# A graph-attention network's middle layer: straight code, and TensorE's work in pairs of units

**Profile.** One profiled execution on the slowest core, in us unless ns is written; L12 is line 12 of the kernel. 1 busy time (PEld: TensorE's weight loads), 2 busy tenths in 40 slices (PEclk: granted clock), 3 DMA queues, 4 the chain that ended last, 5 costly groups with the idle time before them and its releaser, 6 DMA issues.

```text
span 3263.9 us, 56684 instructions
## 1 busy us (share of the span) xinstructions
PE 3139.7 (96%) x18528; PEld 1547.4 (47%) x18528; DVE 2656.6 (81%) x5102; ACT 1696.8 (52%) x3155; POOL 1673.7 (51%) x919
## 2 busy tenths in 40 slices
PE   7999999998999999999999799999999999999997
PEld 3444444435555555555555444444444444444442
DVE  5899999997766667666676389999999999999998
ACT  3444454446666666656665345444445454444443
POOL 3566666663333333333333246666666666666665
PEclk9999999999999999999999899999999999999999
DMA  3233323331011001110000323233333333233331
GB/s 122 107 130 129 129 106 123 119 129 43 33 43 55 32 33 33 43 55 32 33 33 31 119 88 130 109 124 129 129 122 124 132 123 130 108 124 129 129 113 68
DMA packets 117814, 303.89 MB, mean 93 GB/s; under 512 B 7008, under 2 KB 91360, under 8 KB 99232
## 3 DMA queue, kind: packets, MB, share of 16 engines
q1 hardware_dynamic: 114464, 296.63, 24.8%
q10 hardware_dynamic: 3200, 5.60, 0.5%
HBM read 250.70 MB, written 51.51 MB: 93 GB/s over the span
## 4 chain that ended last, share of the span: by engine, by line
PE 88%; DVE 5%; issue 3%; ACT 2%; DMA 1%; POOL 0%; DVEq 0%; SPq 0%; ACTq 0%; POOLq 0%
PE bank L534 23%; PE bank L564 15%; PE bank L567 15%; PE bank L672 7%; PE bank L684 5%; PE bank L705 5%; PE bank L693 4%; PE bank L665 4%; PE bank L715 4%; PE bank L589 2%; DVE wts L1132 2%; PE bank L527 2%; PE bank L540 2%; PE bank L544 1%; ACT hb L801 1%
## 5 line engine op out<-in xcount | busy, mean ns | idle before, releaser
L1132 DVE SCALAR_TENSOR_TENSOR wts<-vb,ucol,bank 128x512 f32<-128x512 f32 x2304 | 1528.3, 738 | 109.9 <-PE bank L567 91.5
L534 PE MATMUL bank<-wcat,hnT 128*128 128x384 f32 x2304 | 798.9, 494 | 3.3 <-ACT hnT L797 3.3
L564 PE MATMUL bank<-wts,negm 128*32 128x512 f32 x4608 | 674.6, 597 | 15.9 <-DVE wts L1132 15.7
L567 PE MATMUL bank<-wts,negm 128*3 128x512 f32 x4608 | 669.8, 594 | 0.0
L1461 POOL TENSOR_SCALAR hn<-zb,rinv 128x512 f32<-128x512 f32 x384 | 266.7, 696 | 654.4 <-DVE rinv L1262 384.6
L534 PEld LDWEIGHTS bank<-wcat,hnT 128*128 128x128 f32 x2304 | 420.2, 190 | 368.1 <-issue 82.9
L1270 DVE COPY wts<-bank 128x512 f32<-128x512 f32 x384 | 260.2, 678 | 171.7 <-PE bank L693 171.3
L1385 POOL TENSOR_TENSOR o<-o,rcp 128x1536 f32<-128x1536 f32 x46 | 128.0, 2782 | 485.7 <-ACT o L837 485.7
L991 ACT ACTIVATE zb<-accT,nmax 128x512 f32<-128x512 f32 x384 | 275.8, 718 | 148.7 <-DVE nmax L1254 134.4
L801 ACT ACTIVATE hb<-bank 128x384 f32<-128x384 f32 x192 | 94.4, 491 | 430.4 <-PE bank L534 430.4
L1254 DVE CUSTOM_DVE_ANT_0 accT<-bank,negm 128x512 f32<-128x512 f32 x384 | 263.6, 687 | 66.5 <-PE bank L684 49.2
(11 more groups left out here) (100 smaller groups left out, 4197.4 us busy)
## 6 DMA issues: line engine op xcount, KB each, us to landing
vb<-vd SPq DMA_DIRECT2D x144, 1024.0 KB, 6.6
out<-res SPq DMA_DIRECT2D x64, 768.0 KB, 3.6
xin<-out SPq DMA_DIRECT2D x46, 768.0 KB, 4.9
maskb<-adj_t SPq DMA_DIRECT2D x48, 512.0 KB, 7.2
res<-out SPq DMA_DIRECT2D x16, 768.0 KB, 4.7
xin<-x SPq DMA_DIRECT2D x14, 768.0 KB, 4.6
maskb<-adj SPq DMA_DIRECT2D x16, 256.0 KB, 6.3
wcat<-gat_w ACTq DMA_DIRECT2D x2, 1152.0 KB, 9.1
```

What stands on the lines that cost most here:

```text
L534: last = nc.tensor.matmul(bank[:, 0:D], hnT[:, c, n * P:(n + 1) * P], wcat[:, c, cols], start=c == 0, stop=c == KC - 1)
L564: nc.tensor.matmul(acc[32 * q:32 * q + 32, :], vals[:, s, t, Q * g + q, :], wts[:, v % 2, tt, q, :], start=t == 0, stop=t == NT - 1, tile_ ...
L567: last = nc.tensor.matmul(den[32 * q:32 * q + GROUPS, :], dden[:, s, t, Q * g + q, 2 - g:5 - g], wts[:, v % 2, tt, q, :], start=g == 0 and ...
L1132: last = nc.vector.scalar_tensor_tensor(out=wts[:, v % 2, tt, q, :], in0=vb[:, Q * g + q, :], scalar=ucol[:, s, t, Q * g + q:Q * g + q + 1 ...
```

**Starting point.**

| | before |
|---|---|
| median of 3 runs | 3265.27 us (3263.36 to 3266.85) |
| profiled execution, its own time | 3265.67 us |
| its span in the trace | 3263.9 us |
| TensorE (PE) busy, whole span | 3139.7 us, 96% |
| VectorE (DVE) busy | 2656.6 us, 81% |
| ScalarE (ACT) busy | 1696.8 us, 52% |
| GpSimd (POOL) busy | 1673.7 us, 51% |
| 1160 to 1280 us, in the middle layer: PE / DVE / ACT / POOL | 116.15 / 81.87 / 74.67 / 41.52 of 120 us |
| granted TensorE clock there | 1.00 |

**Computes.**

```python
h = jnp.maximum(_layernorm(x, axis=-1), 0.0)
x = x + _L1_gnn_ref(h, ..., adj)

q = _heads(seq_inputs @ Wq + bq)
k = _heads(seq_inputs @ Wk + bk)
v = _heads(seq_inputs @ Wv + bv)
scores = jnp.einsum('bhqd,bhkd->bhqk', q, k) / np.sqrt(HEAD_SIZE)
bias = jnp.where(graph_mask, 0.0, NEG)[:, None]
probs = jax.nn.softmax(scores + bias, axis=-1)
ctx = jnp.einsum('bhqk,bhkd->bhqd', probs, v)
return ctx @ Wf + bf
```

**Patch.** The loop over graphs becomes straight code on all engines. TensorE handles two units in one go at each even u: the scores of units u+1 and u+2, the tasks of u, the turns of units u-3 and u-2, the tasks of u+1, and then `context`, where one is due. VectorE masks units u+1 and u+2 at the head of each even unit; what it does afterwards in each unit (`invert`, `copy_probT` of unit u-4, `residual`) is as before. The split of q follows one unit behind its projection, that of k two. ScalarE and GpSimd keep their order.

```diff
@@ -305,19 +304,13 @@
             return ring[pos % len(ring)]
 
         def mha_units(eng, at, drain, between=None):
-            for u in range(CUT):
+            for u in range(UNITS):
                 at(0, 0, u, False, True)
                 if between is not None:
                     between(u)
-            with eng.Fori(0, B // 2 - 1) as j:
-                for s in range(2):
-                    i = j * 2 + s
-                    for u in range(CUT, UNITS):
-                        at(i, s, u, True, True)
-                    for u in range(CUT):
-                        at(i + 1, 1 - s, u, True, True)
-            for u in range(CUT, UNITS):
-                at(B - 2, 0, u, True, True)
+            for i in range(1, B - 1):
+                for u in range(UNITS):
+                    at(i, i % 2, u, True, True)
             for u in range(UNITS):
                 at(B - 1, 1, u, True, False)
             drain(B - 1, 1)
...
@@ -474,10 +467,9 @@
                     met(sp)
                     sp.dma_start(res[:, :, :], nodes(out[i + 1])).then_inc(m_x_in, 16)
 
-                with sp.Fori(0, B // 2 - 1) as j:
-                    for s in range(2):
-                        turn(j * 2 + s, s, True)
-                        next_x(j * 2 + s)
+                for i in range(B - 2):
+                    turn(i, i % 2, True)
+                    next_x(i)
                 turn(B - 2, 0, False)
                 next_x(B - 2)
                 turn(B - 1, 1, False)
...
@@ -717,11 +709,7 @@
                     last.then_inc(m_out_done, 1)
 
 
-                def at(i, s, u, prev, nxt):
-                    if u < UNITS - 1:
-                        score(i, u + 1)
-                    elif nxt:
-                        score(i + 1, 0)
+                def tasks(i, s, u, prev, nxt):
                     if nxt and u in TASK_AT:
                         mtask(i + 1, 1 - s, TASK_AT[u])
                     if prev and u in LATE_AT:
...
@@ -730,10 +718,26 @@
                         mtask(i, s, M_FIRST + u)
                     if prev and u in OUT_AT:
                         project(i - 1, OUT_AT[u])
+
+                def turns(i, s, u, prev):
                     if u >= TURN:
                         turn_probs(i, u - TURN)
                     elif prev:
                         turn_probs(i - 1, u - TURN + UNITS)
+
+                def at(i, s, u, prev, nxt):
+
+                    if u % 2:
+                        return
+                    score(i, u + 1)
+                    if u + 2 < UNITS:
+                        score(i, u + 2)
+                    elif nxt:
+                        score(i + 1, 0)
+                    tasks(i, s, u, prev, nxt)
+                    turns(i, s, u, prev)
+                    turns(i, s, u + 1, prev)
+                    tasks(i, s, u + 1, prev, nxt)
                     if u >= AT_PV and (u - AT_PV) % 8 == 0:
                         context(i, s, (u - AT_PV) // 8)
                     elif prev and (u + UNITS - AT_PV) // 8 == 2 and (u + UNITS - AT_PV) % 8 == 0:
...
@@ -1277,7 +1281,14 @@
                     nc.vector.tensor_tensor(res[:, t, :], out_ps[:, 0:D], res[:, t, :], ALU.add).then_inc(m_out_read, 1)
 
                 def at(i, s, u, prev, nxt):
-                    masked(i, s, u)
+                    if not prev and M_FIRST + u - 2 in splits(0) and u >= 2:
+                        split(i, M_FIRST + u - 2)
+                    if u % 2 == 0:
+                        masked(i, s, u + 1)
+                        if u + 2 < UNITS:
+                            masked(i, s, u + 2)
+                        elif nxt:
+                            masked(i + 1, 1 - s, 0)
                     if u >= 1:
                         invert(i, u - 1)
                     elif prev:
...
@@ -1289,14 +1300,12 @@
                     if prev and u in OUT_AT:
                         residual(i - 1, OUT_AT[u])
 
-                    if nxt and TASK_AT.get(u - 2) in SPLIT:
-                        split(i + 1, TASK_AT[u - 2])
-                    if prev and TASK_AT.get(u - 2 + UNITS) in SPLIT:
-                        split(i, TASK_AT[u - 2 + UNITS])
-                    if prev and LATE_AT.get(u - 2) in SPLIT:
-                        split(i, LATE_AT[u - 2])
-                    if not prev and M_FIRST + u - 2 in splits(0) and u >= 2:
-                        split(i, M_FIRST + u - 2)
+
+                    for back, kind in ((1, "q"), (2, "k")):
+                        if nxt and (TASK_AT.get(u - back) in SPLIT and MTASKS[TASK_AT[u - back]][0] == kind):
+                            split(i + 1, TASK_AT[u - back])
+                        if prev and (LATE_AT.get(u - back) in SPLIT and MTASKS[LATE_AT[u - back]][0] == kind):
+                            split(i, LATE_AT[u - back])
                     if nxt and u == AT_STATS:
                         stats(i + 1, 1 - s)
                     if nxt and u == AT_STATS + 1:
...
@@ -1329,6 +1338,7 @@
                 yield
                 dve.wait_ge(wts_ready, before * VISITS)
                 dve.wait_ge(z_biased, before)
+                masked(0, 0, 0)
                 mha_units(dve, at, drain, between)
 
             walk(dve, gat, mha)
```

More of the change, by code:

```diff
@@ L79 @@
 OUT_AT = {6: 0, 7: 1, 8: 2, 9: 3}
-CUT = 11
 AT_X = 16
@@ L1032, in between @@
                         exps(before - 1)
-                    if u == CUT - 1:
+                    if u == AT_PV - 2:
                         act.wait_ge(res_ready, before)
```

**Forecast.** The prediction took TensorE to bound the middle layer. New waits of 10 us a graph, 150 us in 15 graphs, less 30 us saved, on top of the time before, gave 3385 us, with a range of 3325 to 3435 us.

**Outcome.** The kernel now needs 5.7% more time.

| | before | after |
|---|---|---|
| median | 3264.32 us (3262.9 to 3266.85) | 3451.26 us (3444.14 to 3453.01) |
| ratio, 95% interval | | 1.0566 (1.0551 to 1.0582) |
| span of the profiled execution | 3263.9 us | 3450.4 us |
| mean granted TensorE clock | 0.995 | 0.986 |

What follows compares the result with a forecast made beforehand.

Steps and rivals of the forecast that it cites:

- Who sets the time: In the middle layer TensorE sets the time, busy 116.15 of 120 us; VectorE had a third of its time free.
- The main cause: TensorE's turn of u-2 needs VectorE's copy of u-4, now behind two masks: possible about 2.9 us after the first score.
- The single waits: TensorE stands about 1.4 us at units 2, 4, 20, 22, about 1 us at 10, 12, some 2.5 us at 16.
- the sum: Over the whole kernel: 10 us of new waits a graph, 150 us in 15 graphs, less 30 us saved.
- The savings: On TensorE: some 24 us from the earlier split of q and straight code, 6 us from pairs of score and turn.

**Why the prediction was wrong in size and right in direction.**

The time was forecast as 3385 us (3325 to 3435) and came out as 3451.26 us.

**Who sets the time: right.** TensorE was said to bound the middle layer, so that each wait of it counts. After the change the other engines are busy as long as before, and TensorE's new idle time is most of the loss.

**The main cause: right.** The forecast was that TensorE's second turn in a pair waits for VectorE's copy of unit u-4, since that copy stands behind the masks of the two scores just issued. The trace after has 105 waits for that copy, 155.1 us, up to 1950 us. With VectorE's copies moved ahead, and all else of the change kept, the kernel took 3267.44 us, 184 us less than with the change (3451.26 us). A kernel with straight code and the earlier split but no pairs took 3252.59 us, so of the 199 us that the pairs cost as they were built, 184 us are VectorE's order of work.

**The single waits: nearly right, one missed.** Forecast: 1.4 us at units 2, 4, 20 and 22, 1 us at 10 and 12, 2.5 us at 16. Measured in one graph: 1.45, 2.48, 1.45, 1.67, 1.01 and 1.01 us, and at 16 1.16 us for the copy with 0.80 us for the split of k behind it. Only unit 4 was far off: at unit 3 VectorE works for some 2.5 us on the next graph's layer-norm statistics, ahead of the masks of unit 4 (from 1311.88 us to the mask at 1314.57 us in the trace after), and the forecast left them out. In all 11 us a graph instead of 10, so 167 us (155.1 + 11.9) where 150 were forecast.

**The step that failed is the sum: what a wait costs beyond the wait.** The forecast was 120 us over the time before, and 187 us were measured. The sum took each idle microsecond as a microsecond and the clock as constant, so both terms that follow, 39 us together, stood at nothing. A turn that starts behind a wait costs 0.16 us more than the idle time shown, 17 us in all (105 x 0.16). And behind some of the waits the granted clock fell to its lower level, 1.2 GHz, which made 14 graphs 22 us longer (1112.8 us, where 14 of the shortest, of 77.9 us, would be 1090.6). The Trainium skill, "TensorE: Matmul & The Clock Gate", Part 1, has the array's clock at one of two rates, according to how busy TensorE has been lately. The trace agrees: the same six matmuls took 2.17 us in one graph and 3.27 us in another, where the granted clock read 0.52 behind two waits.

**The savings were taken too high.** 24 us were expected of the straight code and the split, and 6 us of the pairs. Straight code alone brought 10.7 us (3254.03 us), with the 12 us of waits at the turn of the loop gone. The earlier split of q on top of it brought 1.4 us more (3252.59 us), where 13.6 us were expected: the projection to v at unit 17 then waits 1.37 us for the split of k, where the one at 16 had waited about 1 us for that of q. In the kernel after, that wait for k is 11.9 us, and it stands among the new waits. The pairs saved nothing: without the copies' wait they still cost 15 us (3267.44 against 3252.59 us), 9 of them as 0.65 us in each of 14 graphs. About 0.2 of the 0.65 us is a longer wait for the split of k (23.2 against 20.5 us in 15 graphs); where the rest lies stays open.

**The sum as measured.** New waits 167, starting again 17, clock 22, less the old waits of 26 us, is 180 of the 187 us. These terms stop at 1950 us, before the last graph is done; the eight waits for a copy behind that, 9.8 us, more than cover the other 7 us.

**What to carry to other kernels.**

When one engine's work is grouped in pairs, group that of its partner so that whatever frees a buffer comes ahead of whatever waits for new data: a short copy behind a wait in an in-order program is as late as that wait. A wait taken away can be found again one unit on, as here the split of q by that of k, so follow the chain behind it before its time is put into a sum. And on a saturated TensorE price waits above their idle time: the matmuls behind them may run at half the clock.

**What the runs showed of the hardware.**

TensorE's granted clock fell behind short waits, though not each time: over the 3 us that follow it read 0.61 behind a single wait of 2.12 us (with the copy moved ahead of the masks), and 0.52 behind waits of 1.17 and 0.80 us within 4 us (with the change as it was); but about the same two waits, 1.16 and 0.80 us, in another graph of that kernel left it at 1.00. Moving work so that TensorE waits less in total but in longer pieces (138 instead of 167 us, the longest 4.0 instead of 2.9 us) made the kernel no faster (3460.56 against 3451.26 us), with the mean clock at 0.976 instead of 0.986.
